# Pairwise bilinear products: a field's partners cut at 16 and the rest, instead of into even parts

## What was changed

Fields 0 to 6 have 23 to 17 partners, more than a slot holds, and are cut in two. Before, the cut was even: 11 + 12, 11 + 11, 10 + 11, 10 + 10, 9 + 10, 9 + 9, 8 + 9. Now it is 16 + 7, 16 + 6, 16 + 5, 16 + 4, 16 + 3, 16 + 2, 16 + 1. The other fields, the number of products, the slots' order and the columns computed stay as they are. Matmuls of a tile's products go from 102 to 90.

```diff
     for i in range(FIELDS):
         partners = F - 1 - i
-        n = -(-partners // SLOT_PAIRS)
-        cut = [partners * c // n for c in range(n + 1)]
-        products += [(i, a, b - a) for a, b in zip(cut, cut[1:])]
+        products += [(i, a, min(SLOT_PAIRS, partners - a)) for a in range(0, partners, SLOT_PAIRS)]
     PRODUCTS = len(products)
```

## What the kernel has to compute

```python
# x: (4096, 24, 64) float32, W: (276, 64, 64) float32
i_idx, j_idx = pairs of combinations(range(24), 2)
y = einsum('bpe,pef->bpf', x[:, i_idx, :], W) * x[:, j_idx, :]     # (4096, 276, 64)
```

## The kernel as it stood

| | before |
|---|---|
| time, median of 3 | 811.64 us (810.85 to 811.93) |
| span of the profiled execution | 810.4 us |
| TensorE matmuls busy | 763.9 us (94%), 4736 |
| weight loads busy | 666.7 us (82%) |
| VectorE busy | 684.6 us (84%) |
| ScalarE busy | 280.5 us (35%) |
| GpSimd busy | 135.3 us (17%) |
| DMA | 319.32 MB, mean 394 GB/s |

### One profiled run, no edit

The page is one execution under the profiler, slowest core; times in us unless marked ns, Lnnn a source line. Parts: engine busy times, 40 slices in busy tenths (PEclk is TensorE's granted clock), DMA queues, the critical chain, the costliest instruction groups (busy, mean ns, idle before and its releaser), DMA issues.

```text
span 810.4 us, 14250 instructions
## 1 busy us (share of the span) xinstructions
PE 763.9 (94%) x4736; PEld 666.7 (82%) x4736; DVE 684.6 (84%) x968; ACT 280.5 (35%) x231; POOL 135.3 (17%) x44
## 2 busy tenths in 40 slices
PE   4779999999999999999999999999999999999995
PEld 3668888888888888888888888888888888888883
DVE  6859888889888888988888988888988888898886
ACT  3543333432333442333443333343233344233320
POOL 5561111101111101111100111110111110111100
PEclk9999999999999999999999999999999999999998
DMA  9979999999999999999999999999999999998888
GB/s 210 295 294 406 409 405 408 409 415 413 408 407 408 405 404 421 408 408 406 407 402 420 413 403 411 403 409 411 415 407 406 409 403 406 420 409 372 365 367 366
DMA packets 42207, 319.32 MB, mean 394 GB/s; under 512 B 4752, under 2 KB 4752, under 8 KB 21456
## 3 DMA queue, kind: packets, MB, share of 16 engines
q1 hardware_dynamic: 37584, 293.95, 89.8%
q10 hardware_dynamic: 4608, 25.17, 8.2%
HBM read 29.69 MB, written 289.41 MB: 394 GB/s over the span
## 4 chain that ended last, share of the span: by engine, by line
PE 84%; ACT 8%; DVE 3%; POOL 2%; issue 1%; DMA 1%; ACTq 0%; DVEq 0%
PE slot L296 63%; PE slot L285 21%; ACT xt_sb L195 8%; POOL w_split L254 2%; DVE out_sb L365 1%; DVE w_split L339 1%; DMA out_sb<-w_dram 1%; DVE w_split L342 1%; POOL x_split L242 0%; ACT w_split L189 0%; ACTq L178 0%; DVEq L96 0%
## 5 line engine op out<-in xcount | busy, mean ns | idle before, releaser
L365 DVE TENSOR_TENSOR out_sb<-slot,x_sb 128x640 f32<-128x640 f32 (+9 forms) x960 | 666.1, 763 | 110.1 <-PE slot L296 108.2
L296 PE MATMUL slot<-w_split,xt_sb 128*128 128x512 f32 (+7 forms) x3264 | 635.4, 346 | 11.6 <-DVE out_sb L365 3.2
L296 PEld LDWEIGHTS slot<-w_split,xt_sb 128*128 128x128 f32 x3264 | 507.2, 191 | 90.3 <-DVE out_sb L365 15.8
L195 ACT CAST xt_sb<-slot 128x1024 fp32r<-128x1024 f32 x192 | 187.8, 979 | 494.7 <-PE slot L285 494.7
L285 PE MATMUL slot<-identity,x_split 128*128 128x128 f32 x1472 | 198.9, 278 | 26.6 <-ACT xt_sb L195 15.8
L242 POOL TENSOR_TENSOR x_split<-x_sb,x_split 128x1472 fp32r<-128x1472 f32 (+2 forms) x33 | 109.3, 3313 | 616.2 <-ACT x_split L182 616.2
L285 PEld LDWEIGHTS slot<-identity,x_split 128*128 128x128 f32 x1472 | 166.9, 142 | 45.0 <-ACT xt_sb L195 19.3
L182 ACT CAST x_split<-x_sb 128x2944 fp32r<-128x2944 f32 (+2 forms) x33 | 85.3, 2586 | 3.5 <-DMA x_sb<-x_dram 3.5
L254 POOL TENSOR_TENSOR w_split<-out_sb,w_split 64x2624 fp32r<-64x2624 f32 (+4 forms) x5 | 25.2, 5056 | 11.7 <-ACT w_split L189 11.6
L339 DVE CAST w_split<-out_sb 64x1472 fp32r<-64x1472 f32 (+3 forms) x4 | 10.6, 2643 | 7.8 <-DMA out_sb<-w_dram 7.8
L189 ACT CAST w_split<-out_sb 64x2624 fp32r<-64x2624 f32 (+4 forms) x5 | 9.7, 1956 | 2.3 <-DMA out_sb<-w_dram 2.3
## 6 DMA issues: line engine op xcount, KB each, us to landing
out_dram<-out_sb SPq DMA_DIRECT2D x32, 1440.0 KB, 5.4
out_dram<-out_sb SPq DMA_DIRECT2D x32, 1312.0 KB, 5.6
out_dram<-out_sb SPq DMA_DIRECT2D x32, 1184.0 KB, 5.8
out_dram<-out_sb SPq DMA_DIRECT2D x32, 1152.0 KB, 5.0
out_dram<-out_sb SPq DMA_DIRECT2D x32, 1056.0 KB, 6.1
out_dram<-out_sb SPq DMA_DIRECT2D x32, 960.0 KB, 6.1
out_dram<-out_sb SPq DMA_DIRECT2D x32, 928.0 KB, 6.4
out_dram<-out_sb SPq DMA_DIRECT2D x32, 800.0 KB, 6.7
```

Of the source, the lines that this page charges most:

```text
L195: nc.scalar.copy(xt_sb[:, i0:i1].rearrange("p i v b -> p (i v b)"), slots[slot][:, 0:(i1 - i0) * 2 * P]).then_inc(xt_ready, 1)
L296: done = nc.tensor.matmul(slots[slot][:, a * E:b * E], xt_sb[:, i, v, :], w_split[:, (q + a) * E:(q + b) * E], start=(v == 0), stop=(v == 1))
L365: nc.vector.tensor_tensor(out_sb[:, o:o + jn * E], slots[slot][:, 0:jn * E], x_tile[:, xj:xj + jn * E], ALU.mult).then_inc(scaled, 1)
```

## Forecast, written ahead of the run

VectorE's pace through four slots was taken as the bound: 9.89 us to free field 7's slot, plus 0.1 and 0.98, gives 10.98 against 10.23; 0.75 us over 32 tiles is 24 us. Predicted 834 us, range 824 to 842.

## On the chip

Run time went up by 2.3%.

The changed kernel takes 830.02 us (median; 829.76 to 831.02) against 811.36 us before in the same comparison: 1.023 times the time, 95% interval 1.0215 to 1.0244. That is 18.7 us slower, 0.58 us for each of 32 tiles.

A forecast was written before the change was run, and what follows sets the result against it.

The forecast's parts named there:

- the late start: Start of a tile: TensorE needs 0.98 us for the first piece of 1024 columns, so VectorE starts 0.27 us later.
- The sum: Fields 0 to 7: six full slots at 1215 ns and five small pieces, 8.9 us after the 0.98, free field 7's slot.
- 75 ns less for each: VectorE's multiplies in fields 0 to 9: each follows the last after its duration less about 75 ns, here 11 x 75 ns.
- the handover: Before field 7's matmuls: about 0.1 us added after VectorE finishes field 5's first piece.
- the flat 33 ns a matmul: TensorE, fields 0 to 9: each of 66 matmuls carries about 33 ns beside its columns.
- the remainder of the tile: Fields 8, 9 and the tail: TensorE's again, carrying the 0.75 us to the tile's end.
- the 0.75 us: Delay a tile through field 7's matmuls: 10.98 us against 10.23 before.
- 32 such tiles: Whole kernel: 32 tiles of 0.75 us each are 24 us, about 835.
- The worth of 12 matmuls: TensorE, each tile: twelve fewer matmuls would save 0.40 us, 12.7 us in all, if TensorE stayed the bound.
- The strongest other side: Fields 0 to 9: slots drain sooner, TensorE stays the bound, 12 matmuls come off in full, 799 us; chance of faster 0.08.

## Looking back

### Why the prediction was right, and which of its terms were off

**The main cause.** The forecast was slower, 834 us (824 to 842), and the kernel takes 830.0 us against 811.4. The loss is VectorE's pace through a ring of four PSUM slots. A slot can be filled again only when VectorE has multiplied what it holds. With fields 0 to 6 cut at 16 pairs and the rest, TensorE spends 12.80 us of a tile on fields 0 to 9 instead of 12.05, and waits five times there for a full slot to be emptied (multiplies of 1.23 us). What TensorE takes for these fields alone was measured with half of VectorE's multiplied columns in fields 0 to 6 and part of the stores left out: 12.00 us with the even cut and 11.03 us with the new one. So VectorE's pace costs 0.05 us a tile before the change and 1.77 us after it, against 0.97 us that the 12 fewer matmuls save. With only the multiplied columns left out, the new cut took 803.1 us instead of 830.0, while the even cut moved only from 812.1 to 806.2. And with the same 90 matmuls but a cut at 8 and the rest, all work done, the kernel took 812.4 us, as before: fewer matmuls are not by themselves what costs.

**How much of it is the late start.** The forecast counted 0.27 us a tile because VectorE gets its first product only after 16 pairs. It does: 0.97 us into the tile instead of 0.70, and since it then works without a gap, that delay reaches the slot that field 7 needs. The rest, about 0.5 us, was that VectorE must work through a larger sum before this slot is free, since the pieces up to field 5's first one now hold 16 pairs of each field and not about half. With the small piece of each field first, where VectorE starts sooner than in the kernel before, the kernel still took 817.3 us, against 812.1 for the kernel before in the same comparison: the late start is not the whole. No run changes the start alone, so the split into 0.27 and 0.5 us is read from the timeline and not shown by an experiment.

**The sum.** Six full and five small pieces at VectorE's durations, 75 ns less for each, were to free field 7's slot 9.89 us into the tile (the terms as given add up to 9.87). VectorE finished the last of them at 9.84 us, and field 7 started at 439.56 - 429.67 = 9.89 us. The 0.1 us added for the handover, which no row gave, was 0.04 to 0.05, but fields 7 to 9 took 2.91 us where the flat 33 ns a matmul give 2.80. These misses cancel by luck, and fields 0 to 9 came out at the 12.80 us reckoned (12.05 + 0.75).

**What was forgotten.** The forecast let the remainder of the tile carry the 0.75 us to its end unchanged, and that failed by 0.1. Before, the transposes after field 11 waited 0.2 us a tile for a slot that VectorE still held (30 waits, 6.2 us in the span), and in the chain they took 0.98 us instead of 0.88. Now that TensorE comes 0.75 us later and VectorE only 0.27, that slot is free. This remainder got 0.09 us shorter, and a tile grew by 24.70 - 24.05 = 0.65 us (0.63 on the mean of the 30 tiles between the first and the last). The forecast also counted 32 such tiles. Thirty grew, by 19.0 us together; the first tile ends 0.1 us sooner, and the stretch from the last tile's start to the end of the span is 27.8 us instead of 29.1, for a reason that was not looked into. The spans differ by 17.5 us, the medians by 18.7, where the forecast had 24 for the 32 tiles. That is why the time is 4 us under the forecast.

**The worth of 12 matmuls was sized wrong, without effect on the time.** The forecast spread what TensorE needs beyond its columns evenly, 33 ns for each of 66 matmuls, hence 12.7 us. With half of VectorE's columns in fields 0 to 6 and part of the stores left out, so that neither holds TensorE up, the new cut is 30.1 us faster than the even cut, 772.5 against 802.6 us, about 80 ns for each matmul. The surplus is not even: matmuls of 256 columns and more take their columns plus 16 ns, those of 192 and 128 columns about 117 ns at either width, somewhat more than a transpose with its weight load (0.87 us for 8). The change removes narrow ones. The Trainium skill, "TensorE: Matmul & The Clock Gate", LDWEIGHTS (loading the stationary operand), gives a weight load as its columns divided by 1.2, in ns, which is an estimate of 107 ns for 128 columns. The measured 109 and 117 ns lie just above it. But the trace records each of these loads at 187 to 192 ns, overlapping the matmuls, and no run here takes a load away; that the weight load is what sets the step of a narrow matmul is argued, not shown.

**The strongest other side was mis-stated.** The rival forecast, 799 us if TensorE stayed the bound and the 12 matmuls a tile came off in full, has too small a saving, and leaves out a second limit. With only VectorE made lighter, the new cut took 803.1 us, and VectorE waited 51.9 us for stores, whose median time from issue to landing had gone from 5.4 us before to 19.0 (for the largest store). Free of VectorE and with all its output stored, the kernel meets the rate of the stores near 803 us; only with 22% of the stored bytes left out as well did it go to 772.5. So some 8 us of the 30 were to be had here with all output stored.

What stays open: with the small piece of each field first the kernel took 817.3 us, 6 us less than the 823 expected. About 3.5 us of that is again the shorter remainder of the tile (0.11 us); where the remainder comes from was not pursued.

### What to carry to other kernels

A ring of slots is counted in uses, not in bytes: when large and small pieces alternate, four slots hold two large ones, and a producer that was never held up begins to wait. Before pieces are made uneven, add up the consumer's durations to the release that the producer needs, from the first product of the round; that sum gave the release to 0.05 us here. The total of the waits does not rank two cuts: the cut at 8 and the rest waited longer in all (63.9 us of weight loads against 48.3) and was 17.7 us faster. And before a saving is spent, ask what stands next behind the bound: here it was the consumer, and right behind it the stores.

### What the runs showed of the hardware

Matmuls of 128 and 192 columns, each with its own weight load, took about 117 ns in the run with half of VectorE's columns and part of the stores left out, and those of 256 and more their columns plus 16 ns, at a granted clock of 1.00. An average surplus a matmul hides this.

The DMA share does not show whether stores bind. In steady state it is about as high before as with the lighter VectorE, where the stores do bind. Two stretches of each, first of before, in us from the start (span, PE, PEld, DVE, ACT and POOL busy, granted clock, DMA share, GB/s):

```profile
395.00:415.00 20.00, 19.58 (x120) 17.11 (x121) 17.69 (x24) 6.77 (x6) 3.37 (x1) 1.00 1.00 406
415.00:435.00 20.00, 19.42 (x123) 16.93 (x120) 17.32 (x27) 6.41 (x5) 3.37 (x1) 1.00 1.00 405
```

and of the new cut with half of VectorE's columns in fields 0 to 6 left out:

```profile
395.00:415.00 20.00, 19.14 (x116) 16.12 (x116) 14.11 (x24) 8.43 (x7) 0.83 (x1) 1.00 1.01 426
415.00:435.00 20.00, 19.13 (x119) 16.06 (x118) 14.16 (x25) 5.36 (x6) 2.54 (x1) 1.00 1.01 419
```

The time from issue to landing tells them apart, 5.4 us and 19.0 us for the same store. The Trainium skill, "DMA: Bandwidth & Descriptors", Where 436 GB/s comes from, puts the ceiling of the 16 ports at 435 GB/s. The 419 to 426 GB/s of the run that waited for its stores lie just below it. The same section says that the HBM side, about 358 GB/s, binds transfers between HBM (the chip's main memory) and SBUF (the core's own); these stretches of one core moved 405 to 426 GB/s, and the measurement decides. No run here shows which part sets the limit.
